# Selective scan: one product with C in eight moved from GpSimd to VectorE, and the output weights loaded at the scan's end

## The diff under test

Every eighth pair (p % 8 == 4, so 16 of 128) is multiplied by C on VectorE instead of GpSimd. VectorE does it after the first recurrence of the pair that follows. All of these pairs are ones that TensorE sums. The product goes into a buffer of its own, which lies in the place of the output weights; those are therefore no longer loaded at the start of the kernel but by SyncE once TensorE has summed the last such pair. GpSimd's three buffers now turn over its own 112 pairs, and every wait on a product looks at one of two semaphores.

```diff
--- before.py
+++ after.py
@@ -250,7 +250,7 @@
             normed = x[:].rearrange("p m s -> p (m s)")[:, 0:TILES * D].rearrange("p (t d) -> p t d", d=D)
             normalise(nc, "mamba_norm", X, xT, constants, to=normed, affine=(gamma, beta),
                       affine_loaded=(params, PARAMS * 16), arrived=x_arrived,
-                      loads=param_issues + first_issues + second_issues + [(w_out[:], w["W_out"], wide_loaded)])
+                      loads=param_issues + first_issues + second_issues)
 
             sem = ctx.enter_context(semaphores(nc, "mamba"))
 
@@ -404,7 +404,8 @@
             DECAYS, STATES, READS, DIAGS = 3, 4, 3, 4
             decay = [sb(f"decay{h}", [P, C]) for h in range(DECAYS)]
             state = [sb(f"state{h}", [P, PAIR, C]) for h in range(STATES)]
-            read = [sb(f"read{h}", [P, PAIR, C]) for h in range(READS)]
+            read_ring = [sb(f"read{h}", [P, PAIR, C]) for h in range(READS)]
+            read_dve = w_out[:].rearrange("p m d -> p (m d)").rearrange("p (e c) -> p e c", e=PAIR)
             c_all = [sb(f"c_all{h}", [P, C]) for h in range(2)]
             diag_b = [sb(f"diag_b{h}", [P, TB, P]) for h in range(DIAGS)]
             dtxT0 = sb("dtxT0", [P, TB, DI])
@@ -417,6 +418,7 @@
             diag_ready, decay_ready, drive_ready, turn_ready, turn_kept, state_ready, carried, read_ready, summed, y_kept = (
                 sem(n) for n in ("diag_ready", "decay_ready", "drive_ready", "turn_ready", "turn_kept", "state_ready", "carried",
                                  "read_ready", "summed", "y_kept"))
+            read_by_dve = sem("read_by_dve")
 
             UNITS = CHUNKS * NS * IB
             PAIRS_ = UNITS // PAIR
@@ -436,6 +438,23 @@
 
             def of_unit(u):
                 return u // PER, u % PER // IB, u % IB
+
+            def by_dve(p):
+                return p % 8 == 4
+
+            assert not any(by_dve(p) and is_sent(p) for p in range(PAIRS_))
+            dve_upto = list(itertools.accumulate(int(by_dve(p)) for p in range(PAIRS_)))
+            pool_upto = list(itertools.accumulate(int(not by_dve(p)) for p in range(PAIRS_)))
+            pool_pairs = [p for p in range(PAIRS_) if not by_dve(p)]
+
+            def read_of(p):
+                return read_dve if by_dve(p) else read_ring[(pool_upto[p] - 1) % READS]
+
+            def wait_read(eng, p):
+                if by_dve(p):
+                    eng.wait_ge(read_by_dve, dve_upto[p])
+                else:
+                    eng.wait_ge(read_ready, pool_upto[p])
 
             def dtxT(c, tb):
                 return dtxT0[:, tb, :] if c == 0 else x[:, tb, (c - 1) * C:c * C]
@@ -454,8 +473,12 @@
                     for k in range(CHUNKS * NS):
                         c, n = k // NS, k % NS
                         if k >= 2:
-                            sp.wait_ge(read_ready, (k - 1) * IB // PAIR)
+                            for p in range((k - 2) * IB // PAIR, (k - 1) * IB // PAIR):
+                                wait_read(sp, p)
                         sp.dma_start(c_all[k % 2][:], spread_dram[n:n + 1, c * C:(c + 1) * C].broadcast_to([P, C])).then_inc(c_loaded[k % 2], 16)
+                    last = max(p for p in range(PAIRS_) if by_dve(p))
+                    sp.wait_ge(summed, summed_by[last])
+                    sp.dma_start(w_out[:], w["W_out"]).then_inc(wide_loaded, 16)
 
                 @block.tensor
                 def _(pe):
@@ -488,12 +511,12 @@
                     def add_up(p):
                         if is_sent(p):
                             return
-                        pe.wait_ge(read_ready, p + 1)
+                        wait_read(pe, p)
                         c, n, m0 = of_unit(p * PAIR)
                         if c and n == 0:
                             pe.wait_ge(y_kept, (c - 1) * IB + m0 + PAIR)
                         for e in range(PAIR):
-                            last = nc.tensor.matmul(y_ps[:, m0 + e, :], ident[:], read[p % READS][:, e, :], start=(n == 0), stop=(n == NS - 1),
+                            last = nc.tensor.matmul(y_ps[:, m0 + e, :], ident[:], read_of(p)[:, e, :], start=(n == 0), stop=(n == NS - 1),
                                                     skip_group_check=True)
                         last.then_inc(summed, 1)
 
@@ -563,13 +586,24 @@
                         dve.wait_ge(sent[m // PAIR], sent_by[last - STEP + 1 + m // PAIR] * 16)
                         nc.vector.tensor_tensor(y[:, m, c * C:(c + 1) * C], y_ps[:, m, :], y[:, m, c * C:(c + 1) * C], ALU.add).then_inc(y_kept, 1)
 
+                    def read_pair(p):
+                        k = p * PAIR // IB
+                        dve.wait_ge(c_loaded[k % 2], k // 2 * 16 + 16)
+                        dve.wait_ge(state_ready, (p + 1) * PAIR)
+                        if dve_upto[p] > 1:
+                            dve.wait_ge(summed, summed_by[p - 8])
+                        nc.vector.tensor_tensor(read_dve, state[p % STATES][:], c_all[k % 2][:].unsqueeze(1).broadcast_to([P, PAIR, C]),
+                                                ALU.mult).then_inc(read_by_dve, 1)
+
                     for u in range(UNITS):
                         c, n, m = of_unit(u)
                         p = u // PAIR
+                        if u % PAIR == 1 and p and by_dve(p - 1):
+                            read_pair(p - 1)
                         dve.wait_ge(decay_ready, u + 1)
                         dve.wait_ge(drive_ready, u + 1)
                         if p >= STATES and u % PAIR == 0:
-                            dve.wait_ge(read_ready, p - STATES + 1)
+                            wait_read(dve, p - STATES)
                             if p - STATES < (CHUNKS - 1) * PER // PAIR:
                                 dve.wait_ge(carried, p - STATES + 1)
                         if c and u % PAIR == 0:
@@ -584,25 +618,26 @@
 
                 @block.gpsimd
                 def _(pool):
-                    for p in range(PAIRS_):
+                    for r, p in enumerate(pool_pairs):
                         k = p * PAIR // IB
-                        if p * PAIR % IB == 0:
+                        if r == 0 or pool_pairs[r - 1] * PAIR // IB != k:
                             pool.wait_ge(c_loaded[k % 2], k // 2 * 16 + 16)
                         pool.wait_ge(state_ready, (p + 1) * PAIR)
-                        if p >= READS:
-                            if is_sent(p - READS):
-                                pool.wait_ge(sent[(p - READS) % STEP], sent_by[p - READS] * 16)
+                        if r >= READS:
+                            was = pool_pairs[r - READS]
+                            if is_sent(was):
+                                pool.wait_ge(sent[was % STEP], sent_by[was] * 16)
                             else:
-                                pool.wait_ge(summed, summed_by[p - READS])
-                        nc.gpsimd.tensor_tensor(read[p % READS][:], state[p % STATES][:], c_all[k % 2][:].unsqueeze(1).broadcast_to([P, PAIR, C]),
+                                pool.wait_ge(summed, summed_by[was])
+                        nc.gpsimd.tensor_tensor(read_of(p)[:], state[p % STATES][:], c_all[k % 2][:].unsqueeze(1).broadcast_to([P, PAIR, C]),
                                                 ALU.mult).then_inc(read_ready, 1)
                         if is_sent(p):
                             c, n, m0 = of_unit(p * PAIR)
-                            pool.wait_ge(read_ready, p + 1)
+                            pool.wait_ge(read_ready, r + 1)
                             pool.wait_ge(skipped, c * IB + m0 + PAIR)
                             if sent_by[p] > 1:
                                 pool.wait_ge(sent[p % STEP], (sent_by[p] - 1) * 16)
-                            nc.gpsimd.dma_start(y[:, m0:m0 + PAIR, c * C:(c + 1) * C], read[p % READS][:], accum_op=ALU.add).then_inc(sent[p % STEP], 16)
+                            nc.gpsimd.dma_start(y[:, m0:m0 + PAIR, c * C:(c + 1) * C], read_of(p)[:], accum_op=ALU.add).then_inc(sent[p % STEP], 16)
 
 
         with ExitStack() as ctx:
```

## The program it belongs to

```python
def _mamba_core(xn, W_in, conv_w, conv_b, W_x, W_dt, b_dt, A_log, D_skip, W_out):
    ...
    dt = jax.nn.softplus(dt @ W_dt + b_dt)
    A = -jnp.exp(A_log)
    def step(h, inputs):
        dt_t, B_t, C_t, x_t = inputs
        h = jnp.exp(dt_t[..., None] * A) * h + (dt_t * x_t)[..., None] * B_t[:, None, :]
        y = jnp.einsum('bdn,bn->bd', h, C_t)
        return (h, y)
    h0 = jnp.zeros((b, D_INNER, D_STATE), xc.dtype)
    _, ys = jax.lax.scan(step, h0, ...)
    y = ys.transpose(1, 0, 2) + D_skip * xc
    y = y * jax.nn.silu(z)
    return y @ W_out
```

## Where the time went without the edit

| what | value |
|---|---|
| median of 3 runs | 1946.27 us (1945.81 to 1950.29) |
| profiled execution, its own time | 1943.53 us |
| span of the profiled execution | 1941.8 us |
| mean granted TensorE clock | 0.933 |
| busy over the span: TensorE, VectorE, ScalarE, GpSimd | 1664.0, 1131.3, 893.5, 597.6 us |
| products with C on GpSimd: first start, last start | 140.3 us, 531.1 us |

### Profiler output for the unedited kernel

How to read it: one execution, slowest core, us unless ns; L and a number is a source line. 1 busy time by engine, 2 the same in 40 slices (tenths; PEclk the granted TensorE clock), 3 DMA queues, 4 the chain that set the end, 5 groups by cost and what they waited for, 6 DMA issues and landing times. The chain is left out here.

```text
span 1941.8 us, 30569 instructions
## 1 busy us (share of the span) xinstructions
PE 1664.0 (86%) x9903; PEld 1141.3 (59%) x9904; DVE 1131.3 (58%) x2032; ACT 893.5 (46%) x1666; POOL 597.6 (31%) x451
## 2 busy tenths in 40 slices
PE   6989999999877999779999957799998999983693
PEld 3347777777656999559999954233332333352573
DVE  6457787878653444541111125698887888877213
ACT  3477777777403333444344322236665565641111
POOL 0009999999901110013333310310010001000241
PEclk9799999999988999889999988789999999996797
DMA  2005566565515000256777840620202002004264
GB/s 80 3 11 120 120 120 120 115 122 113 118 36 210 0 0 0 79 182 190 235 215 217 233 114 4 219 60 3 60 2 59 3 3 60 2 2 152 66 181 124
DMA packets 92930, 182.11 MB, mean 94 GB/s; under 512 B 14770, under 2 KB 54028, under 8 KB 87292
## 3 DMA queue, kind: packets, MB, share of 16 engines
q1 hardware_dynamic: 67020, 136.76, 22.2%
q0 software_dynamic: 25792, 43.85, 12.9%
HBM read 120.13 MB, written 31.09 MB: 78 GB/s over the span
## 5 line engine op out<-in xcount | busy, mean ns | idle before, releaser
L1982 DVE TENSOR_REDUCE heads_partial<-heads_round 128x1 f32<-128x401 f32 (+11 forms) x715 | 368.3, 575 | 72.9 <-PE heads_round L1886 44.3
L597 POOL TENSOR_TENSOR mamba_read<-mamba_state,mamba_c_all 128x1024 f32<-128x1024 f32 x128 | 323.9, 2739 | 147.0 <-DVE mamba_state L577 145.4
L1966 ACT ACTIVATE heads_probs<-heads_scores 128x1024 f32<-128x1024 f32 (+4 forms) x296 | 259.4, 918 | 208.8 <-PE heads_scores L1914 208.6
L577 DVE TENSOR_TENSOR_SCAN mamba_state<-mamba_decay,mamba_a_log,mamba_ring 128x512 f32<-128x512 f32 x192 | 230.8, 1261 | 58.3 <-ACT mamba_decay L540 34.0
L1886 PE MATMUL heads_round<-heads_k,heads_q 96*128 96x401 bf16 (+11 forms) x715 | 228.5, 361 | 19.2 <-DMA heads_q<-heads_q 10.9
L540 ACT ACTIVATE mamba_decay<-mamba_dt,mamba_rate 128x512 f32<-128x512 f32 x256 | 184.4, 720 | 104.6 <-DVE mamba_state L577 100.2
L484 PEld LDWEIGHTS mamba_ring<-mamba_diag_b,mamba_x 128*128 128x128 f32 x1536 | 180.0, 192 | 26.3 <-issue 22.2
L1886 PEld LDWEIGHTS heads_round<-heads_k,heads_q 96*128 96x128 bf16 x715 | 63.3, 98 | 212.6 <-DVE heads_partial L1982 149.6
L484 PE MATMUL mamba_ring<-mamba_diag_b,mamba_x 128*128 128x128 f32 x1536 | 181.2, 275 | 2.2 <-issue 2.2
L1914 PE MATMUL heads_scores<-heads_q,heads_k 99*128 99x512 bf16 (+4 forms) x592 | 163.2, 357 | 5.0 <-issue 5.0
L496 PE MATMUL mamba_y_ps<-mamba_read,ident 128*128 128x512 f32 x288 | 139.5, 607 | 31.7 <-POOL mamba_read L597 31.7
(11 more groups left out here) (463 smaller groups left out, 2662.4 us busy)
## 6 DMA issues: line engine op xcount, KB each, us to landing
route_W<-in_L_ffn_W_dram SPq DMA_DIRECT2D x39, 1024.0 KB
mamba_inner<-mamba_read POOLq DMA_DIRECT2D x56, 512.0 KB, 5.5
mamba_c_all<-mamba_spread SPq DMA_DIRECT2D x64, 256.0 KB, 3.4
heads_q<-heads_q SPq DMA_DIRECT2D x20, 384.0 KB, 5.6
heads_k<-heads_k SPq DMA_DIRECT2D x20, 300.2 KB, 8.2
route_b<-in_L_ffn_b_dram SPq DMA_DIRECT2D x39, 128.0 KB, 3.2
choice_W<-in_L_ffn_W1T_dram SPq DMA_DIRECT2D x8, 512.0 KB, 3.8
choice_W<-in_L_ffn_W3T_dram SPq DMA_DIRECT2D x8, 512.0 KB, 5.0
```

What stands on the lines that cost most here:

```text
L577: nc.vector.tensor_tensor_scan(state[p % STATES][:, u % PAIR, :], decay[u % DECAYS][:], ring[:, slot_of_unit[u] % RING, :], carry[:, n, m: ...
L597: nc.gpsimd.tensor_tensor(read[p % READS][:], state[p % STATES][:], c_all[k % 2][:].unsqueeze(1).broadcast_to([P, PAIR, C]), ALU.mult).the ...
L1966: nc.scalar.activation(probs[u % 2][0:m, 2 * p:2 * p + 2, c:512], scores[p][0:m, :, c:512], ACT.Exp, scale=SCALE).then_inc(probs_ready, 1)
L1982: V.reduce_max(partial[:, j * GT + t, c:c + 1], source[:, 0:size], AX_X).then_inc(piece_done, 1)
```

## On the chip

New time over old: 1.0093, so slower.

The changed kernel took 1965.79 us (median of 4 executions, 1958.40 to 1968.07) against 1946.04 us (4 executions): a ratio of 1.0093, 95% interval 1.0069 to 1.0116. It is slower, where 1930 us had been predicted. The profiled execution took 1963.80 us, its span is 1961.7 us (1941.8 before), its mean granted clock 0.928 (0.933).

A forecast was written before the change was run, and what follows sets the result against it. GpSimd was taken to set the scan's pace, TensorE close behind. 1.6 us per eight pairs gave 26 us for the scan; less 10 us for interference, the forecast was 1930 us, between 1914 and 1948.

The forecast's parts named there:

- gain of 16 us: Whole kernel: 26 us won in the scan, less 10 us for the two engines' products getting in each other's way.
- With 16 products fewer GpSimd no longer holds TensorE up: Scan: each stretch of four pairs loses TensorE's wait of about 1.1 us, 35 us in 32 stretches.
- The product's own 1.2 us within the run of recurrences: Scan, VectorE's run of six recurrences: its product costs back some 0.6 us in one of two stretches, 10 us.
- 10 us off for the two engines getting in each other's way: Scan: allowance of 10 us for the products of VectorE and GpSimd disturbing each other, taken off the 26 us.
- the full wait: Scan: VectorE's product waits out a running GpSimd product, 40 us against 26 gained, about 1960 us; one chance in eight.
- a relieved GpSimd would often stand idle: Scan: GpSimd, waiting for the next state, often leaves VectorE's product unhindered; reason for giving the wait one in eight.
- The load of the output weights hides: End of the scan: the moved load hides behind the last three pairs; no cost was counted.
- All that follows shifts as a whole: Behind the scan: everything later only shifts in time; no gain or loss was counted there.

## Looking back

### Why the prediction was wrong

The prediction was a gain of 16 us; the kernel lost 20 in the first measurement (1965.79 against 1946.04 us) and 15 in a second one of the same code (1963.86 against 1948.80).

**The main cause of the loss is that VectorE's product and GpSimd's can't run at the same time.** The product of state and C reads two tensors in SBUF, and so does GpSimd's. Alone, VectorE's took 1.20 us; the median of the 16 was 3.40 us, and only three of them found GpSimd idle. The other 13 began 0.08 to 1.70 us after the start of a GpSimd product, and each ended 1.09 us after that one's end. With an operation of the same size and place but one SBUF input, each of the 16 took 1.19 us, 13 of them beside a running GpSimd product; the scan was 393.0 us long instead of 411.3, and the kernel took 1944.35 us against 1948.14 before, ratio 0.9981 (0.9963 to 0.9999). The kind of operation is not the reason: VectorE's operations on two tensors of which one lies in PSUM (128x512) took 0.66 to 0.69 us in the changed kernel's scan, also the three that lay wholly within a GpSimd product. The collision thus costs 18.3 us of the scan, the largest single loss, and some 20 us of the whole time (1965.79 and 1963.86 us against 1944.35): without it the change does no harm. But the gain of 16 us doesn't appear without it either, and that has two other reasons, the first and the last point below. The Trainium skill, "SBUF — State Buffer", section "Who interferes with whom", says that a VectorE instruction with two SBUF inputs contends with a GpSimd instruction that reads SBUF; the trace agrees, 3.40 us against 1.20. "Perfetto Trace Analysis" of the Trainium skill, section "Optimizing Scalar/DVE Operations", warns that moving work between these two engines might not help; that agrees too, with the loss of 0.93%.

Point by point:

- *With 16 products fewer GpSimd no longer holds TensorE up, and each of the 32 stretches of four pairs loses TensorE's wait of 1.1 us.* GpSimd did set the pace, but this term, 35 us before VectorE's own time is taken off, was 11 us too large, the largest miss within the scan. With the 16 products made by nobody the scan fell by 24.1 us (405.9 to 381.8), and of TensorE's wait for GpSimd 12.4 us of 31.7 stayed. The 35 us were also more than that whole wait, beyond which, by the prediction's own words, there was not much to win.
- *The product's own 1.2 us within the run of recurrences costs back some 0.6 us in one of two stretches, 10 us.* Right in size: the one-input operation in that place made the scan 11.2 us longer than no operation (381.8 to 393.0).
- *10 us off for the two engines getting in each other's way.* This step failed too: the term was 18.3 us. The prediction named the full wait as the strongest way to the other side, at 40 us and a time of about 1960 us, but gave it one chance in eight, because a relieved GpSimd would often stand idle. It stood idle for 3 of 16. In the other 13 cases GpSimd was at the pair just before the one that VectorE multiplied, and it came to its idle time only after, for want of the state that the delayed recurrence owed it (46.6 us of such idling, 28.9 with the one-input operation). So the full wait came true, but it cost less than half of its 40 us: VectorE's 16 products took 27.4 us more than 16 x 1.20, and 18.3 us of that reached the scan. That the time came out near 1960 us is partly luck: by that reckoning the scan would have been 14 us longer, but it was 5.4 us longer, and the rest of the loss arose elsewhere.
- *The load of the output weights hides.* Right as far as can be measured: moved alone, it changed the time by a ratio of 1.0009 (0.9984 to 1.0034).
- *All that follows shifts as a whole.* Wrong, and not small. The scan's balance is -24.1 + 11.2 + 18.3 = +5.4 us, where -35 + 10 + 10, about -16, had been forecast; the other 14.5 us of the first profile lie outside it. Of these, 4.8 us lie ahead of the scan. That stretch took 142.6 and 140.5 us in two profiles of the changed kernel and between 137.5 and 142.4 us in the other kernels, whichever place the load had, so its cause stays open. Behind the scan the three profiles without an operation in the product's place took 1398.1 to 1400.3 us, the four with all 16 operations 1404.6 to 1410.3. The longest of these was the one with the one-input operation, so this part isn't the collision's; there it used up nearly all of the 12.9 us that the scan had won over before. What could be followed is TensorE's clock at the opening of the expert routing: in these four profiles TensorE idled 2.33 instead of 1.92 us ahead of the same 16 matmuls, the granted clock then was lower (0.73 to 0.76 over a stretch that had 1.00), and they took 8.72 instead of 7.03 us, some 2 us in all. Why the idle time grew, when the instructions there are the same, wasn't found, and part of the time behind the scan differs between executions of the same code (the self-attention took 43.4 us in one profile of the changed kernel and 39.4 in another). So the size of this part, 6.5 to 12.2 us over the kernel before, was measured; its origin stays open.

### What to carry to other kernels

Before moving an elementwise operation from GpSimd to VectorE, count its SBUF inputs. With two, it waited here for the GpSimd instruction that was running, in 13 cases of 16, and the wait appears in the profile as busy time of VectorE (2.91 us on average, with no idle time before), not as idle time. Price it at its own length plus what is left of the other engine's instruction, as a rule and not as a risk, if GpSimd is the engine that is never idle. How much of that reaches the time is another question: here 18.3 us of 27.4. And do not count the whole wait for the relieved engine as won: 12.4 us of 31.7 stayed when the work was simply left out.

### What the runs showed of the hardware

- The wait was on VectorE's side: GpSimd's products kept their median of 2822 ns, while VectorE's 16 took 46.6 us instead of 16 x 1.20 = 19.2. The 13 that met a GpSimd product ended 1.09 us after it, wherever in it they had begun.
- A one-input operation of 128x1024 floats ran beside GpSimd's product in 1.19 us. An operation on two tensors of 128x512, one of them in PSUM, ran within a GpSimd product in 0.68 us, the same as without one.
- An idle time of TensorE that was 0.41 us longer (2.33 instead of 1.92) went with a fall of its granted clock, to 0.50 (1.2 GHz) for part of the 16 matmuls behind it, and they took 1.69 us more; so in four profiles of four. Ahead of the self-attention's first matmuls an idle time of 2.25 us went with the lower clock in one profile of the changed kernel and with 1.00 in the other.
